# First W piece in plain fp32, A in two transfers, x's maximum moved, second factor in three products

### What is the reference?

```python
base = einsum('btd,od->bto', x, W)                 # x: 256 x 1024 per core, W: 1024 x 1024
logits = einsum('btd,ed->bte', x, Wr) + bias       # 8 experts, bias 5.0 on the expert of ids
gates = softmax over the top 2 of logits, scattered
h = einsum('btd,erd->bter', x, A)                  # A: 8 experts x 16 rows
y = base + 2.0 * einsum('bter,bte,eor->bto', h, gates, B)
out = x + (silu(y @ W_gate.T) * (y @ W_up.T)) @ W_down.T     # 3584 wide, fp16 weights
```

### What was edited?

Piece 0 of W (block 0, chunks 0 and 1) is multiplied as it lies, in plain fp32, without a cast; of the warm-up products three before the casts become two, and the later two wait for the high half of x alone. A comes in two transfers of four chunks and is copied in three parts of 2, 2 and 4 chunks; routing follows in three parts. The maximum of x goes ahead of the low half of x's last two chunks. B and the turned vectors are each cast to a high part (ScalarE) and a low part (VectorE), and the plain product per block becomes three fp32r products. Declarations of semaphores are left out here.

```diff
 KB = 1024
 X_PAIRS = 4
-A_CUTS = (0, 2, 8)
+A_CUTS = (0, 2, 4, 8)
+A_HALF = 4
 SEEN_Y = 6
 SINGLE = 4
 GU_SLOTS = 8
 TAIL = 6
 WARM = 12
-HOLD = 3
+HOLD = 2
 HOLD_CAST = 2
-DIRECT = 0
+DIRECT = 1
 def adaln_ffn(nc, xT, ids, W, WrT, AT, BT, Wgu, Wd, outT):
...
         w_raw = sb("w_raw", 48, [P, OC, KC, P], F32)
         w_lo = sb("w_lo", 48, [P, OC, KC, P], F32R)
         bt_raw = sb("bt_raw", 80, [ER, OC * P], F32)
+        bt_hi = sb("bt_hi", 84, [ER, OC * P], F32R)
+        bt_lo = sb("bt_lo", 88, [ER, OC * P], F32R)
         wr_raw = sb("wr_raw", 173, [P, KC, E], F32)
         hg = sb("hg", 100, [P, TT, ER], F32)
-        hgT = sb("hgT", 101, [ER, T], F32)
+        hgT = sb("hgT", 101, [ER, 2, T], F32R)
         w_hi = sb("w_hi", 104, [P, OC, KC, P], F32R)
         xs = sb("xs", 136, [P, KC, 2, T], F32R)
         ar = sb("ar", 160, [P, KC, RC], F32)
...
             load_w(5)
             load_x(1)
             sp.dma_start(wr_raw[:], WrT).then_inc(d_wr, 16)
-            sp.dma_start(a_raw[:], AT).then_inc(d_a, 16)
+            for i, ks in enumerate((slice(0, A_HALF), slice(A_HALF, KC))):
+                sp.dma_start(a_raw[:, ks], AT[:, ks]).then_inc(d_a[i], 16)
             sp.dma_start(ids_sb[:], ids.broadcast_to([P, 1])).then_inc(d_ids, 16)
             for i in range(EARLY, EARLY + 5):
                 load_w(i)
...
                 pe.wait_ge(s_wr, 1)
                 pe.wait_ge(s_ar, part + 1)
-                pe.wait_ge(d_x[part], 16)
+                pe.wait_ge(d_x[int(part > 0)], 16)
                 for k in range(A_CUTS[part], A_CUTS[part + 1]):
                     for t in range(TT):
                         at = slice(t * P, (t + 1) * P)
                         mm = MM(banks[:, t, 0:RC], x_raw[:, k, at], ar[:, k], start=(k == 0), stop=(k == KC - 1))
-                if part:
+                if part == 2:
                     mm.then_inc(s_route, 1)
             def base(i):
...
             def lora(o):
                 if o == 0:
-                    pe.wait_ge(s_ht, 1)
-                    pe.wait_ge(d_bt, 16)
-                MM(y_at(o), bt_raw[:, o * P:(o + 1) * P], hgT[:], start=False, stop=True,
-                   skip_group_check=True).then_inc(s_y, 1)
+                    pe.wait_ge(s_htl, 1)
+                    pe.wait_ge(s_btlo, 1)
+                out = y_at(o)
+                at = slice(o * P, (o + 1) * P)
+                MM(out, bt_hi[:, at], hgT[:, 0], start=False, stop=False, skip_group_check=True)
+                MM(out, bt_hi[:, at], hgT[:, 1], start=False, stop=False, skip_group_check=True)
+                MM(out, bt_lo[:, at], hgT[:, 0], start=False, stop=True, skip_group_check=True).then_inc(s_y, 1)
             def gate_up(m):
                 pe.wait_ge(d_gu[m % GU_SLOTS], 16 * (m // GU_SLOTS + 1))
...
             pe.wait_ge(d_x[0], 16)
             warm(HOLD)
-            pe.wait_ge(s_xlo, 1)
+            pe.wait_ge(s_xhi, 1)
             warm(HOLD_CAST)
             for i in range(EARLY):
                 mm = base(i)
...
                     mm.then_inc(s_half, 1)
             route(0)
             route(1)
+            route(2)
             for o in range(4):
                 base(EARLY + o)
             turn()
...
                 V.tensor_reduce(mx[:, 0, MX_X:MX_X + 1], x_raw[:, head:KC], AX.XY, ALU.max,
                                 apply_absolute_value=True).then_inc(s_xmax, 1)
+            def b_low():
+
+                dve.wait_ge(s_bthi, 1)
+                V.tensor_tensor(bt_lo[:], bt_raw[:], bt_hi[:].bitcast(F32), ALU.subtract).then_inc(s_btlo, 1)
+
+            def turned_low():
+
+                dve.wait_ge(s_hth, 1)
+                V.tensor_tensor(hgT[:, 1], banks[:, 0, 0:T], hgT[:, 0].bitcast(F32), ALU.subtract).then_inc(s_htl, 1)
+
             def b_max():
-                dve.wait_ge(d_bt, 16)
                 V.tensor_reduce(b_part[:], bt_raw[:, SEEN_Y * P:OC * P], AX.X, ALU.max,
                                 apply_absolute_value=True).then_inc(s_bmax, 1)
                 dve.wait_ge(s_bmax, 1)
...
                 w_low(i)
             x_low(1)
             x_low(2)
+            x_max()
             x_low(3)
             w_low(EARLY)
             language_bias()
...
             gates()
             w_low(EARLY + 4)
             half_max()
+            b_low()
             w_low(EARLY + 5)
-            x_max()
+            turned_low()
             w_low(EARLY + 6)
             b_max()
             w_max(6)
...
                 S.copy(w_hi[:, o0:o1, k0:k1], w_raw[:, o0:o1, k0:k1]).then_inc(s_whi, 1)
             def a_copy(part):
-                act.wait_ge(d_a, 16)
+                act.wait_ge(d_a[A_CUTS[part] // A_HALF], 16)
                 ks = slice(A_CUTS[part], A_CUTS[part + 1])
                 S.copy(ar[:, ks, 0:ER], a_raw[:, ks]).then_inc(s_ar, 1)
...
                 act.wait_ge(s_diff, 1)
                 S.activation(ex[:], ex[:], ACT.Exp).then_inc(s_exp, 1)
-            def turned():
+            def turned_high():
                 act.wait_ge(s_tr, 1)
-                S.copy(hgT[:], banks[:, 0, 0:T]).then_inc(s_ht, 1)
+                S.copy(hgT[:, 0], banks[:, 0, 0:T]).then_inc(s_hth, 1)
             def y_split_high(i):
                 o = Y_ORDER[i]
...
             act.wait_ge(s_idle, 1)
             S.copy(start_up[:], idle[:, 0:1])
             x_high(0)
-            for i in range(EARLY):
+            for i in range(DIRECT, EARLY):
                 w_high(i)
             x_high(1)
             x_high(2)
...
             S.copy(ar[:, :, ER:RC], wr_raw[:]).then_inc(s_wr, 1)
             a_copy(0)
             a_copy(1)
+            a_copy(2)
             x_high(3)
             for i in range(EARLY, EARLY + 3):
                 w_high(i)
             gates()
             for i in range(EARLY + 3, EARLY + 5):
                 w_high(i)
+            act.wait_ge(d_bt, 16)
+            S.copy(bt_hi[:], bt_raw[:]).then_inc(s_bthi, 1)
             w_high(EARLY + 5)
-            turned()
+            turned_high()
             w_high(EARLY + 6)
             w_high(EARLY + 7)
             for i in range(OC):
```

More of the change, by code:

```diff
@@ L150, in adaln_ffn @@
         d_x = [sem(f"d_x{i}") for i in range(2)]
-        d_a = sem("d_a")
+        d_a = [sem(f"d_a{i}") for i in range(2)]
         d_wr, d_ids, d_bt = sem("d_wr"), sem("d_ids"), sem("d_bt")
@@ L162, in adaln_ffn @@
         s_route, s_diff, s_exp, s_hg = sem("s_route"), sem("s_diff"), sem("s_exp"), sem("s_hg")
-        s_tr, s_ht = sem("s_tr"), sem("s_ht")
+        s_bthi, s_btlo = sem("s_bthi"), sem("s_btlo")
+        s_tr, s_hth, s_htl = sem("s_tr"), sem("s_hth"), sem("s_htl")
         s_y = sem("s_y")
```

### Where does the old version spend its time?

One profiled execution on the slowest core, in us unless ns is written; L12 is line 12 of the kernel. 1 busy time (PEld: TensorE's weight loads), 2 busy tenths in 40 slices (PEclk: granted clock), 3 DMA queues, 4 the chain that ended last, 5 costly groups with the idle time before them and its releaser, 6 DMA issues.

```text
span 189.9 us, 2564 instructions; the slowest of 8 cores (187.1 to 189.9 us)
## 1 busy us (share of the span) xinstructions
PE 183.6 (97%) x937; PEld 99.4 (52%) x937; DVE 101.9 (54%) x235; ACT 61.1 (32%) x132; POOL 2.6 (1%) x19
## 2 busy tenths in 40 slices
PE   7599999999999999999999999999999999999993
PEld 2199999984444444444444444444444344444442
DVE  0256699963655454553554545667775932443223
ACT  3357513056334333334243333366534100000000
POOL 0010000000000000000000000000000000000000
PEclk9969999999999999999999999999999999999999
DMA  5999999800968978978896550000000010000000
GB/s 59 238 331 311 297 315 362 293 20 7 373 230 260 313 293 243 347 260 273 308 289 238 158 179 0 0 0 2 3 0 0 0 55 28 31 13 15 28 28 29
DMA packets 9484, 29.55 MB, mean 156 GB/s; under 512 B 1280, under 2 KB 3328, under 8 KB 9472
## 3 DMA queue, kind: packets, MB, share of 16 engines
q1 hardware_dynamic: 9472, 29.40, 47.6%
HBM read 28.34 MB, written 1.05 MB: 155 GB/s over the span
## 4 chain that ended last, share of the span: by engine, by line
PE 77%; issue 13%; DMA 4%; DVE 3%; ACT 1%; POOLq 0%; POOL 0%; DVEq 0%
PE banks L318 40%; PE banks L342 19%; PE banks L285 4%; PE banks L288 4%; PE banks L287 4%; DMA x_raw<-xT 4%; PE banks L256 2%; PE banks L303 2%; DVE h L554 1%; PE banks L339 1%; PE banks L246 1%; ACT h L699 0%; DVE xs L399 0%; ACT xs L646 0%; DVE hf L533 0%
## 5 line engine op out<-in xcount | busy, mean ns | idle before, releaser
L318 PE MATMUL banks<-y,gu_ring 128*128 128x512 f16 x448 | 96.9, 379 | 0.0
L318 PEld LDWEIGHTS banks<-y,gu_ring 128*128 128x128 f16 x448 | 43.8, 98 | 52.8 <-DVE y L512 0.2
L342 PE MATMUL banks<-h,wd 128*128 128x512 f16 x218 | 47.5, 379 | 0.1
L342 PEld LDWEIGHTS banks<-h,wd 128*128 128x128 f16 x218 | 21.2, 98 | 26.2 <-DVE h L554 0.9
L526 DVE TENSOR_TENSOR up_sum<-banks,low_sums 128x256 f32<-128x256 f32 x28 | 11.9, 425 | 33.1 <-ACT low_sums L687 33.1
L693 ACT ACTIVATE sg<-gate_sum,y_sc 128x256 f32<-128x256 f32 x28 | 14.2, 508 | 21.6 <-DVE gate_sum L520 21.6
L285 PE MATMUL banks<-xs,w_hi 128*128 128x256 f32 x64 | 19.8, 310 | 0.0
L680 ACT COPY low_sums<-banks 128x256 f32<-128x256 f32 x28 | 10.3, 369 | 27.3 <-PE banks L318 27.3
L288 PE MATMUL banks<-xs,w_lo 128*128 128x256 f32 x64 | 18.6, 291 | 0.0
L287 PE MATMUL banks<-xs,w_hi 128*128 128x256 f32 x64 | 18.6, 291 | 0.0
L564 DVE SCALAR_TENSOR_TENSOR o_sb<-banks,h_sc,x_raw 128x256 f32<-128x256 f32 x8 | 3.9, 483 | 21.6 <-PE banks L342 21.6
(11 more groups left out here) (75 smaller groups left out, 76.0 us busy)
## 6 DMA issues: line engine op xcount, KB each, us to landing
gu_ring<-Wgu SPq DMA_DIRECT2D x28, 512.0 KB, 5.8
wd<-Wd SPq DMA_DIRECT2D x8, 896.0 KB, 7.7
w_raw<-W SPq DMA_DIRECT2D x8, 384.0 KB, 11.0
outT<-o_sb SPq DMA_DIRECT2D x8, 128.0 KB, 1.9
x_raw<-xT SPq DMA_DIRECT2D x1, 768.0 KB, 8.0
w_raw<-W SPq DMA_DIRECT2D x4, 128.0 KB, 7.1
w_raw<-W SPq DMA_DIRECT2D x2, 256.0 KB, 7.3
a_raw<-AT SPq DMA_DIRECT2D x1, 512.0 KB, 8.3
```

The costliest lines, as they stand in the source:

```text
L318: mm = MM(banks[:, gu_bank(m, s), :], w[:, s, k, :], y[:, k].rearrange("p a t -> p (a t)"), start=(k == 0), stop=(k == KC - 1), skip_group ...
L342: mm = MM(bank, wd[:, o, m, :], h[:, m].rearrange("p a t -> p (a t)"), start=(m == ms[0]), stop=(m == ms[-1]))
```

### How fast was the old version?

| | us |
|---|---|
| time, median of 3 | 192.63 (192.35 to 217.43) |
| the profiled execution's own time | 192.03 |
| its span, core 3 (slowest) | 189.9, mean granted clock 0.991 |
| spans of cores 0, 6 | 189.1 (0.997), 189.0 (1.000) |
| spans of cores 1, 2, 4, 5, 7 | 188.3, 188.2, 188.0, 188.0, 187.1 |
| core 3, TensorE busy | 183.6 (97%) |
| core 3, VectorE busy | 101.9 (54%) |
| core 3, ScalarE busy | 61.1 (32%) |
| core 3, granted clock from 8 to 10 us, 10 to 15 us, after | 0.74, 0.76, 1.00 |

### What happened to the run time?

Faster: a run takes 0.75% less time than it did.

| | before | after |
|---|---|---|
| median of 12 executions, us | 192.66 | 191.25 |
| ratio, 95% interval | | 0.9925 (0.990 to 0.995) |
| profiled execution, its time | 192.03 | 190.97 |
| slowest core, span and clock | core 3, 189.9, 0.991 | core 4, 189.0, 1.000 |
| fastest core, span | core 7, 187.1 | core 5, 186.6 |

Two of the twelve executions of before, at 217.4 us, are left out of the ratio.

A forecast was written before the change was run, and what follows sets the result against it. TensorE, never resting before the first gate product, was taken as the bound, with routing limited by A. Core 3 falls 1.8 us, cores 0 and 6 0.8, the slowest about 1.6, taken as 1.3: 192.6 to 191.3 us, range 190.2 to 192.7.

The forecast's parts named there:

- The clock's part need not come in every run, so I take 1.3.: Whole kernel: the slowest core's span falls about 1.6 us, cut to 1.3 because half clock may not recur every run.
- Starting the first piece plain gives about 1 us, no work is added.: Start of TensorE's split products: piece 0 run plain avoids the wait for the first high and low cast, about 1 us.
- earlier starts help only until A is there: Start of routing: it sits just behind ScalarE's first copy of A, so earlier products gain only until A arrives.
- A's first half lands 0.8 us sooner, routing 1.5 and 0.5 us earlier.: Routing: half of A landing 0.8 us sooner lets it start near 15.1 us, 1.5 sooner on core 3, 0.5 on core 6.
- The three products save 0.5 us, of which 0.3 count.: Second factor: 24 products at 0.12 us replace 8 at about 0.43, saving TensorE 0.5; VectorE's low half limits it to 0.3.
- VectorE sheds the maximum of x and takes on two subtractions of 1.2 and 0.4 us.: VectorE, logits to maxima: sheds 1.74 us, adds subtractions of 1.2 and 0.4, so the scale of y moves only with routing.
- The shorter warm-up leaves more cores at half clock.: Past the first pieces: part of the strongest way to slower, with the turned factor's low half holding up TensorE; 193.5 us.

### Why the time came out as predicted, and where the reasons did not

**The time.** 191.3 us was predicted, 191.25 measured, ratio 0.9925. Both the direction and the size held. The account of where it comes from held in part, and that the size agrees so closely is luck: 1.3 us was booked for earlier starts and cheaper products, while in the repeated measurement, told next, the gain of the slowest core came from the clock.

**The main cause** is that the slowest core of an execution less often runs a stretch of its start at half clock. One such stretch costs 1.7 us (on the slowest core of the profile before, the clock at 0.50 from about 9 to 12.4 us of the span); call a core with one, its mean clock under 0.995, a half-clock core. When both kernels were measured again side by side on one chip, the kernel before had half-clock cores in 45 of 144 core executions and one of them was the slowest in 18 of 18 executions; with the whole change it was 10 of 72, and the slowest in 2 of 9. The slowest core's median span fell from 191.4 to 189.9 us, about one such stretch. With 1.7 us taken off each core's span per stretch (an estimate), the slowest core's median is 189.7 before and 189.8 after: nothing of the gain is left there. The cores at full clock averaged 188.49 and 188.48. The chain of products moved too, but less: over all eight cores the mean gain was 0.55 us, and 0.37 of it is what the clock's loss fell by. In the first measurement of the changed kernel the slowest core was a half-clock one in 5 of 12 executions; for the kernel before only one execution of that measurement has its spans on record, so the sum cannot be made there. On another chip, with all changed but the second factor, some 0.4 us of a 1.5 us gain stayed when the clock was taken off.

**Which part of the change spares the clock** is not shown. Of core executions, 32% were at half clock in the kernel before, 22% with the plain first piece alone, 24% with everything but it, and 17% in the changed kernel and three variants of it that keep both. With the plain first piece alone the slowest core was still a half-clock one in 9 of 10 executions, at a ratio of 0.9984; with everything but it in 15 of 19, at 0.9962 and 0.9979 in two measurements. All three intervals reach 1.

**"The clock's part need not come in every run, so I take 1.3."** This is the step that failed. The clock was booked as an extra on one core of one profile, 0.3 us of it taken off. The executions show it as the rule: the slowest core of the kernel before was a half-clock one in 43 of 45. One profile with one such core among eight looks like an accident; the list of spans and clocks of all executions showed that the maximum over eight cores nearly always picks one.

**"Starting the first piece plain gives about 1 us, no work is added."** Hardly any work was added: where nothing held it up, the next product followed the start of the two plain ones by 0.71 us (two in the later row of five take 0.79), and the six split ones take 0.72. But the gain was handed back twice. On seven of eight cores of the changed kernel piece 1 began only 1.22 to 1.31 us behind the plain products, because its low half was not ready (TensorE's weight load waited 0.54 us for VectorE on the slowest core). And alone the plain first piece gave a ratio of 0.9984 (0.994 to 1.003): in its profile routing starts 0.50 us behind the first copy of A on all eight cores, so the earlier products end in a wait for A. That earlier starts help only until A is there had been said, and it held more strictly than thought.

**"A's first half lands 0.8 us sooner, routing 1.5 and 0.5 us earlier."** Too large, and none of the rows it rests on gives the 0.8. From the cast of x's second part to the first copy of A it was 1.81 us in the mean of the eight cores before, 1.32 after, 1.46 in a second execution after, and 1.46 with A in one transfer but all else changed. ScalarE's own casts fill 1.19 us of that. The mean start of routing moved 0.67 us, and that of the latest core 0.64 (16.63 to 15.99), not 1.5.

**"The three products save 0.5 us, of which 0.3 count."** The sum was right, the reason was not. From the first product of the second factor to the first gate product TensorE takes 9.38 to 9.49 us instead of 9.90, and the first gate product does come that much sooner. The scale of y is not in its way. What comes back is behind it: the gate products then wait for y's low halves in six places, 1.6 us in all at the weight loads against 0.2 before, and the stretch from there to the end grows by 0.2 us. With one plain product per block put back alone the ratio to before was 0.9934, against 0.9927 for the whole change, so this part is worth nothing that these runs can measure; 0.3 us would be within their intervals.

**"VectorE sheds the maximum of x and takes on two subtractions of 1.2 and 0.4 us."** Right: they took 1.21 and 0.42. With the maximum put back late alone, the ratio was 1.0001, and TensorE waited 1.53 us for y on all eight cores. So with the new casts in place the maximum has to move: left late, it takes the whole gain.

**"The shorter warm-up leaves more cores at half clock."** It did not come out so; the share of half-clock cores fell, from 31% to 14% on one chip.

**What stays open.** Whether the plain piece spares the clock because it fills TensorE's wait for the casts or because the warm-up products stand closer was not tried apart. A gap is not enough by itself: in the changed kernel one core waited 1.87 us for x and kept its clock, and in another execution one waited 1.13 and 0.37 us and lost it. How much the two transfers of A give is not settled.

### What carries over to other kernels?

When the metric is the slowest of eight cores, read the spans and clocks of every execution before costing a change: a loss that hits one core in three set the time in 43 of 45 executions here. Before an early stage is made faster, look at what its follower waits for on each core; here, with the first piece plain and nothing else changed, it was the transfer of A on all eight, and the products' gain ended there. And do not set a busy time, which runs to the end of the last product, against a spacing of starts. Splitting a plain fp32 product into three moves work from TensorE to engines that may be as close to the path, and should be costed with both.

### What did the runs show of the hardware?

A half-clock stretch takes 1.7 us or, on two cores, 3.4 us of full-speed time, never another amount in these profiles. Plain fp32 products of 128 by 256 followed each other 0.4 us apart in a row of five; the two of the first piece were busy 1.03 to 1.13 us together at full clock, but the next product could start 0.71 us behind their start. Times of the same kernel differed by chip or hour: the changed kernel took 191.25 and 192.13 us, with the kernel before at 192.66 and 193.30 beside it, and only the ratios, 0.9925 and 0.9927, agreed.
